# One load for key weights and context of a depth block: four first loads in place of eight, ten warm-ups in place of eleven

**Trace summary.** How to read it: one execution, slowest core, us unless ns; L and a number is a source line. 1 busy time by engine, 2 the same in 40 slices (tenths; PEclk the granted TensorE clock), 3 DMA queues, 4 the chain that set the end, 5 groups by cost and what they waited for, 6 DMA issues and landing times.

```text
span 165.0 us, 2654 instructions; the slowest of 8 cores (164.6 to 165.0 us)
## 1 busy us (share of the span) xinstructions
PE 159.1 (96%) x993; PEld 122.1 (74%) x997; DVE 133.2 (81%) x268; ACT 125.0 (76%) x187; POOL 6.0 (4%) x14
## 2 busy tenths in 40 slices
PE   8999999999999999999999999999999799998992
PEld 2588888889998999899888789999954344443461
DVE  1464799589998899969599797998989989989861
ACT  4262687878896987979968889899999889985100
POOL 1000000000350000000000000040000000000000
PEclk9999999999999999999999999999999999999999
DMA  4999999999127003999000999813500130428533
GB/s 129 224 312 285 318 353 326 335 225 265 55 31 82 0 4 95 272 330 299 33 0 14 280 250 312 268 30 60 147 0 0 38 78 2 81 47 155 98 128 98
DMA packets 14204, 24.99 MB, mean 151 GB/s; under 512 B 7344, under 2 KB 7984, under 8 KB 12656
## 3 DMA queue, kind: packets, MB, share of 16 engines
q1 hardware_dynamic: 13600, 23.84, 50.7%
q0 software_dynamic: 512, 0.92, 4.0%
q10 hardware_dynamic: 80, 0.07, 0.2%
HBM read 21.41 MB, written 0.92 MB: 135 GB/s over the span
## 4 chain that ended last, share of the span: by engine, by line
PE 88%; DMA 6%; ACT 2%; issue 1%; DVE 1%; SPq 0%
PE slot L1151 23%; PE slot L1333 13%; PE slot L1295 6%; PE slot L1350 4%; PE slot L1290 3%; PE slot L1284 3%; PE slot L1285 3%; PE slot L1303 3%; PE slot L1307 3%; PE slot L1304 3%; DMA kv_raw<-in_kvT 3%; DMA hqT<-hq 3%; PE slot L1273 2%; PE slot L1278 2%; PE slot L1274 2%; PE slot L1203 2%
## 5 line engine op out<-in xcount | busy, mean ns | idle before, releaser
L790 ACT ACTIVATE unused<-arrived 128x2048 int8<-128x2048 f32 x12 | 22.9, 1910 | 0.1
L1333 PE MATMUL slot<-up_cut,xqT 128*128 128x512 bf16 x48 | 18.2, 379 | 0.2
L1333 PE MATMUL slot<-gate_cut,xqT 128*128 128x512 bf16 x45 | 17.1, 379 | 1.0 <-ACT xqT L880 1.0
L870 ACT ACTIVATE probs<-slot,negmax 112x750 f32<-112x750 f32 x16 | 14.1, 884 | 3.7 <-DVE negmax L1118 3.6
L1130 DVE TENSOR_TENSOR turned_lo<-slot,turned_hi 128x672 fp32r<-128x672 f32 (+1 forms) x20 | 15.4, 803 | 1.4 <-ACT turned_hi L875 1.0
L1118 DVE TENSOR_REDUCE negmax<-slot 112x1 f32<-112x750 f32 x16 | 14.5, 927 | 0.2 <-PE slot L1290 0.2
L875 ACT ACTIVATE turned_hi<-slot 128x672 fp32r<-128x672 f32 (+1 forms) x20 | 13.0, 693 | 0.7 <-PE slot L1295 0.6
L1130 DVE TENSOR_TENSOR v_lo<-slot,v_hi 128x1024 fp32r<-128x1024 f32 x6 | 7.3, 1225 | 6.4 <-ACT v_hi L875 6.4
L1151 PE MATMUL slot<-wV_hi,kv_lo 128*128 128x512 f32 x30 | 11.9, 397 | 0.0
L1151 PE MATMUL slot<-wV_hi,kv_hi 128*128 128x512 f32 x30 | 11.8, 392 | 0.0
L1151 PE MATMUL slot<-wV_lo,kv_hi 128*128 128x512 f32 x30 | 11.7, 390 | 0.0
(11 more groups left out here) (165 smaller groups left out, 423.2 us busy)
## 6 DMA issues: line engine op xcount, KB each, us to landing
arrived<-in_wffn SPq DMA_DIRECT2D x12, 1024.0 KB, 11.7
kv_raw<-in_kvT SPq DMA_DIRECT2D x4, 375.0 KB, 9.8
wQ_raw<-in_wqT SPq DMA_DIRECT2D x1, 1024.0 KB, 11.2
wO_raw<-in_woT SPq DMA_DIRECT2D x1, 1024.0 KB, 14.1
xln<-in_x SPq DMA_DIRECT2D x2, 448.0 KB, 11.1
x<-in_x SPq DMA_DIRECT2D x2, 448.0 KB, 15.6
x<-in_bo POOLq DMA_DIRECT2D x4, 224.0 KB, 6.9
wK_raw<-in_wkT SPq DMA_DIRECT2D x3, 256.0 KB, 5.5
```

The source lines that it names most:

```text
L790: nc.scalar.activation(unused[:], arrived[:, p, :], ACT.Abs, accum_out=sums[:, m, p:p + 1])\
L870: nc.scalar.activation(probs[:, u[2] % 2, u[3], 0:LK], psum[slot][0:QR, WIDE], ACT.Exp, bias=negmax[:, i:i + 1], accum_out=rowsum[:, i:i + ...
L1333: last = nc.tensor.matmul(u[:, n * BANK:n * BANK + D], xqT[:, k, tile_rows(b)], side(m, k, a[0]), start=k == 0, stop=k == KD - 1)
```

**Timings so far.**

| what | value |
|---|---|
| time, median of 3 runs (lowest) | 167.01 us (166.89 us) |
| the profiled execution's own time; its span | 166.8 us; 165.0 us |
| spans of the 8 cores; granted clock | 164.6 to 165.0 us; 0.997 to 1.0 |
| TensorE (PE) busy | 159.1 us (96%) |
| VectorE (DVE), ScalarE (ACT) busy | 133.2 us (81%), 125.0 us (76%) |
| chain that ended last, by engine | PE 88%, DMA 6%, ACT 2% |
| context loads (kv_raw), 4 issues listed | 9.8 us from issue to landing, median |
| key weight loads (wK_raw), 3 issues | 5.5 us from issue to landing, median |

**Task.**

```python
x = x + xattn(layernorm(x), ctx_768, Wq, Wk, Wv, Wo, bo)
x = x + ffn(layernorm(x), w_gate, w_up, w_down)

# xattn
qp, kp, vp = q @ Wq.T, kv @ Wk.T, kv @ Wv.T          # kv: 750 x 384, Wk: 512 x 384
attn = softmax(einsum('bhqd,bhkd->bhqk', qh, kh) * 128 ** -0.5)
y = einsum('bhqk,bhkd->bhqd', attn, vh) -> (b, lq, 512) @ Wo.T + bo

# ffn, I = 2048
g, u = bitlinear(x, w_gate), bitlinear(x, w_up)      # rows of x to 8 bits, weights to -1, 0, 1 times a scale
y = bitlinear(square(relu(g)) * u, w_down)
```

**Modification.** The host puts the turned key weights and the first item's turned context side by side in one tensor of 384 x 1262, and both stand side by side in SBUF (beside_raw; the low parts share its place). Block 0 is loaded in two parts, 1024 columns (all key weights and 512 of the context) and then 238; blocks 1 and 2 come in one load each. ScalarE now rounds the key weights of block 0 in two halves, behind the first load, and TensorE waits for the first half at the first product and for the second at head 2. In block 1 the weights and both parts of the context wait for the same load. The warm-ups on the second kind of operand go from nine to eight.

```diff
@@ -58,7 +58,7 @@
 
 BY_DMA = tuple(range(LAST))
 
-WARM_UP_ONES, WARM_UP = 2, 9
+WARM_UP_ONES, WARM_UP = 2, 8
 
 HALVED = (0, 1)
 
@@ -352,8 +352,9 @@
         return nc.dram_tensor(name, shape, dt, kind=kind).ap()
 
     x = dram("in_x", (B * LQ, D))
-    kvT = dram("in_kvT", (B, DC, LK))
-    weights_d = {"K": dram("in_wkT", (DC, D)), "Q": dram("in_wqT", (D, D)), "V": dram("in_wvT", (DC, D)),
+    first_d = dram("in_first", (DC, D + LK))
+    later_kvT = dram("in_later_kvT", (B - 1, DC, LK))
+    weights_d = {"Q": dram("in_wqT", (D, D)), "V": dram("in_wvT", (DC, D)),
                  "O": dram("in_woT", (D, D))}
     bo = dram("in_bo", (1, D))
     wffn = dram("in_wffn", (MATS * PIECES, 128, PIECE))
@@ -402,6 +403,8 @@
 
         def weight(n):
             w_hi[n] = sb(f"w{n}_hi", [128, depth[n], D], fp32r)
+            if n == "K":
+                return
             low = place[0]
             w_lo[n] = sb(f"w{n}_lo", [128, depth[n], D], fp32r)
             w_raw[n] = sb(f"w{n}_raw", [128, depth[n], D], at=low)
@@ -415,8 +418,10 @@
         weight("V")
         kv_hi = sb("kv_hi", [128, KC, LP], fp32r)
         low = place[0]
-        kv_lo = sb("kv_lo", [128, KC, LP], fp32r)
-        kv_raw = sb("kv_raw", [128, KC, LP], at=low)
+        beside_lo = sb("beside_lo", [128, KC, D + LP], fp32r)
+        beside_raw = sb("beside_raw", [128, KC, D + LP], at=low)
+        w_lo["K"], kv_lo = beside_lo[:, :, 0:D], beside_lo[:, :, D:D + LP]
+        w_raw["K"], kv_raw = beside_raw[:, :, 0:D], beside_raw[:, :, D:D + LP]
         kv_region = Region(kv_region, place[0] - kv_region)
         k_region = place[0]
         k_hi = sb("k_hi", [128, H, LK], fp32r)
@@ -519,7 +524,7 @@
 
         const_in = sem("const_in")
         const16_in = sem("const16_in")
-        wk_in = [sem(f"wk_in{k}") for k in range(KC)]
+        first_in = sem("first_in")
         w_in = {n: sem(f"w{n}_in") for n in "QO"}
         wv_in = [sem(f"wv_in{k}") for k in range(KC)]
         wk_hi_done = sem("wk_hi_done")
@@ -527,7 +532,6 @@
         w_hi_done = {n: sem(f"w{n}_hi_done") for n in "QVO"}
         lowered_by = {engine: sem(f"lowered_by_{engine}") for engine in LOWERED}
         kv_in = [sem(f"kv_in{k}") for k in range(KC)]
-        kv_first_in = [sem(f"kv_first_in{k}") for k in HALVED]
         kv_first_hi_done = sem("kv_first_hi_done")
         kv_first_vector_hi_done = sem("kv_first_vector_hi_done")
         kv_hi_done = sem("kv_hi_done")
@@ -598,7 +602,7 @@
                 sp.dma_start(w_raw[n][:], weights_d[n].rearrange("(t p) n -> p t n", p=128)).then_inc(w_in[n], 16)
 
             def load_kv(b, k):
-                sp.dma_start(kv_raw[:, k, 0:LK], kvT[b, k * 128:(k + 1) * 128, :]).then_inc(kv_in[k], 16)
+                sp.dma_start(kv_raw[:, k, 0:LK], later_kvT[b - 1, k * 128:(k + 1) * 128, :]).then_inc(kv_in[k], 16)
 
             def load_pieces(m):
                 for p in range(PIECES):
@@ -610,13 +614,12 @@
 
             for k in range(KC):
                 rows = slice(k * 128, (k + 1) * 128)
-                sp.dma_start(w_raw["K"][:, k, :], weights_d["K"][rows, :]).then_inc(wk_in[k], 16)
-                if k in HALVED:
-
-                    sp.dma_start(kv_raw[:, k, 0:CA], kvT[0, rows, 0:CA]).then_inc(kv_first_in[k], 16)
-                    sp.dma_start(kv_raw[:, k, CA:LK], kvT[0, rows, CA:LK]).then_inc(kv_in[k], 16)
+                if k == 0:
+
+                    sp.dma_start(beside_raw[:, k, 0:D + CA], first_d[rows, 0:D + CA]).then_inc(first_in, 16)
+                    sp.dma_start(beside_raw[:, k, D + CA:D + LK], first_d[rows, D + CA:]).then_inc(kv_in[k], 16)
                 else:
-                    load_kv(0, k)
+                    sp.dma_start(beside_raw[:, k, 0:D + LK], first_d[rows, :]).then_inc(kv_in[k], 16)
             for k in range(KC):
                 sp.dma_start(w_raw["V"][:, k, :], weights_d["V"][k * 128:(k + 1) * 128, :]).then_inc(wv_in[k], 16)
             sp.dma_start(xln[:], rows_of(x, 0)).then_inc(xln_in, 16)
@@ -824,13 +827,19 @@
                     .then_inc(converted_by["scalar"], 1)
 
             for k in range(KC):
-                act.wait_ge(wk_in[k], 16)
+                if k == 0:
+
+                    act.wait_ge(first_in, 16)
+                    for n in range(2):
+                        part = slice(n * D // 2, (n + 1) * D // 2)
+                        nc.scalar.activation(w_hi["K"][:, k, part], w_raw["K"][:, k, part], ACT.Copy).then_inc(wk_hi_done, 1)
+                    act.wait_ge(kv_in[k], 16)
+                    nc.scalar.activation(kv_hi[:, k, CA:LK], kv_raw[:, k, CA:LK], ACT.Copy).then_inc(kv_hi_done, 1)
+                    continue
+                act.wait_ge(kv_in[k], 16)
                 nc.scalar.activation(w_hi["K"][:, k, :], w_raw["K"][:, k, :], ACT.Copy).then_inc(wk_hi_done, 1)
                 if k in HALVED:
-                    if k not in HALVED_BY_VECTOR:
-                        act.wait_ge(kv_first_in[k], 16)
-                        nc.scalar.activation(kv_hi[:, k, 0:CA], kv_raw[:, k, 0:CA], ACT.Copy).then_inc(kv_first_hi_done, 1)
-                    act.wait_ge(kv_in[k], 16)
+                    nc.scalar.activation(kv_hi[:, k, 0:CA], kv_raw[:, k, 0:CA], ACT.Copy).then_inc(kv_first_hi_done, 1)
                     nc.scalar.activation(kv_hi[:, k, CA:LK], kv_raw[:, k, CA:LK], ACT.Copy).then_inc(kv_hi_done, 1)
                 else:
                     round_kv(0, k)
@@ -1069,9 +1078,9 @@
                 nc.vector.memset(warm[:, n::2], value).then_inc(warm_set, 1)
             for k in range(KC):
                 if k in HALVED_BY_VECTOR:
-                    dve.wait_ge(kv_first_in[k], 16)
+                    dve.wait_ge(first_in, 16)
                     nc.vector.tensor_copy(kv_hi[:, k, 0:CA], kv_raw[:, k, 0:CA]).then_inc(kv_first_vector_hi_done, 1)
-                dve.wait_ge(wk_hi_done, k + 1)
+                dve.wait_ge(wk_hi_done, k + 2)
                 nc.vector.tensor_tensor(w_lo["K"][:, k, :], w_raw["K"][:, k, :], w_hi["K"][:, k, :].bitcast(fp32),
                                         ALU.subtract).then_inc(wk_lo_done, 1)
                 if k in HALVED_BY_VECTOR:
@@ -1191,7 +1200,7 @@
                     return part["K"][:, k, h_ * HD:(h_ + 1) * HD]
 
                 for k in range(KC):
-                    pe.wait_ge(wk_hi_done, k + 1)
+                    pe.wait_ge(wk_hi_done, k + 2 if k else 1)
                     for first, n in KEYS:
                         if first == 0 and k in HALVED_BY_VECTOR:
                             pe.wait_ge(kv_first_vector_hi_done, HALVED_BY_VECTOR.index(k) + 1)
@@ -1200,6 +1209,8 @@
                         else:
                             pe.wait_ge(kv_hi_done, k + 1)
                         for h_ in range(H):
+                            if (k, first, h_) == (0, 0, H // 2):
+                                pe.wait_ge(wk_hi_done, 2)
                             nc.tensor.matmul(to(h_, first, n), w(w_hi, k, h_), kv_hi[:, k, first:first + n],
                                              start=k == 0, stop=False)
                     pe.wait_ge(wk_lo_done, k + 1)
...
+    first = [np.concatenate([turned(L0_xattn_Wk), kvT[c, 0]], axis=1) for c in range(CORES)]
...
```

More of the change, by code:

```diff
@@ L1465 @@
     shared = {
-        "in_wqT": turned(L0_xattn_Wq), "in_wkT": turned(L0_xattn_Wk),
+        "in_wqT": turned(L0_xattn_Wq),
         "in_wvT": turned(L0_xattn_Wv), "in_woT": turned(L0_xattn_Wo),
@@ L1474 @@
     kvT = np.ascontiguousarray(np.transpose(np.asarray(ctx_768), (0, 2, 1))).reshape(CORES, B, DC, LK)
+    first = [np.concatenate([turned(L0_xattn_Wk), kvT[c, 0]], axis=1) for c in range(CORES)]
     nc = bacc.Bacc("TRN2", target_bir_lowering=False, num_devices=1, dynamic_dma_scratch_size=4096)
     build_program(nc)
-    r = run_bass_kernel_spmd(nc, [{"in_x": rows[c], "in_kvT": kvT[c], **shared} for c in range(CORES)],
+    r = run_bass_kernel_spmd(nc, [{"in_x": rows[c], "in_first": first[c], "in_later_kvT": np.ascontiguousarray(kvT[c, 1:]), **shared} for c in range(CORES)],
                              core_ids=list(range(CORES)))
```

**Effect.** New time over old: 1.0099, so slower.

The changed kernel takes 168.84 us (median of 11 runs, 167.54 to 169.5) against 167.36 us: ratio 1.0099, 95% interval 1.0082 to 1.0117. It is slower by 1%. The 167.36 us is the median of all 11 runs of the kernel before, of which five took 188.97 to 189.42 us, while the ratio compares the changed kernel with the other six alone (166.89 to 167.36 us).

What follows compares the result with a forecast made beforehand. TensorE was taken to bound the kernel. Most of a 0.53 us wait and 0.1 us of earlier start, less 0.1 to 0.2 us at block 1, gave 0.3 us saved: 166.7 us, range 166.1 to 167.5.

Steps and rivals of the forecast that it cites:

- one warm-up less: Before the first keys: dropping one warm-up (0.43 us) allows TensorE to start them at about 5.3 us, 0.1 us earlier.
- the strongest way to slower: First load lands at 5.2 or later, TensorE idles, first four products at low clock: costs 0.8 us, 167.5 us; no separate chance.
- The landing of the joined first load: Start of block 0: the joined load, carrying the same 512 KB as two before, was put at 4.6 to 4.9 us.
- the 5.3 forecast: First keys of block 0: TensorE can start at about 5.3 us, 0.1 us earlier than before.
- The wait for the 238 columns: After four products of block 0: most of a 0.53 us standstill removed, columns landing near 5.9, rounded by 6.3.
- block 1, coming whole: Second block: landed at 8.5, weights and first columns rounded afterwards (0.63 us each), ready at 9.8; 0.1 to 0.2 us lost.
- the forecast gain of 0.3 us: Whole kernel: the sum of gains and losses at the start, 0.3 us saved, passing to the end.
- TensorE sets the end: Whole span: TensorE is busy nearly throughout, its longest later wait 1.0 us, so time saved early reaches the end.

**Why the prediction was wrong.**

The prediction said 0.3 us faster, 166.7 us (166.1 to 167.5). The kernel became slower, 168.84 against 167.36 us, ratio 1.0099.

**The main cause is TensorE's clock.** With one warm-up less and with the first data later on some cores, TensorE stands idle before the first keys (0.18 to 1.93 us on the eight cores of the profiled execution, at most 0.30 in the kernel before), and on one or two cores of eight it then works them at the low level, 1.2 GHz. The metric is the slowest core, so one is enough. In the profiled execution that core idled for 1.93 us, its granted clock was 0.50 from 7 to 10 us, and it needed 4.41 us where another core of the same execution, whose data came 0.17 us later, needed 2.82. From the first product of the second depth block (block 1) on, every core of both kernels took the same 154.7 to 154.9 us, so nothing was lost later. The runs bear it out from both sides. With the joined loads kept and one warm-up put back, the kernel took 167.49 us (ratio 1.0039), and 2 runs of 10 had a core over 166.0 us. With five products more behind the ten warm-ups it took 167.71 us (1.0049) and no core of 32 was over 165.9 us. With the eight loads of before and eight warm-ups in all, none of the loads of the change, it took 168.21 us (1.0088), and the first eight products of the keys took 2.88 us on one of its slow cores and 1.62 on a fast one. With the eight loads and ten warm-ups, 4 runs of 10 had a core at 166.6 to 166.8 us, and of the 20 runs of the kernel before that kept a granted clock near 1, none had one over 165.8. So both parts of the change bring such cores: the missing warm-up alone in 4 of 10 runs, the joined loads alone in 2 of 10, the two together in 9 of 11. The low clock came in two ways. On the traced core of the changed kernel it was high when the keys began and fell at 7 us. With eight warm-ups it had not risen by the end of the warm-ups on either of two cores, and on the slow one it was still low for all of the first eight products.

The Trainium skill (TensorE: Matmul & The Clock Gate, Part 1: The HAM clock gate) puts it as "the default state is throttled, and activity releases the throttle", and says that the moment of release differs from run to run. The traces agree: in one execution of the changed kernel the same eight warm-ups took between 2.83 and 3.62 us on the eight cores, so the clock rose at different moments. Where it rises early, the warm-ups are over early, and the idle time up to the first data is longer by as much.

**The step that failed is the weighing of the idle time.** The prediction took one warm-up less (0.43 us) as free, since the data would be there at 5.3 us. It named the low clock as the strongest way to slower, still low for the first four products, at 0.8 us of cost and 167.5 us, and kept it out of the sum. But the warm-ups can end earlier by more than the one that was taken away: on the core from which the prediction was read, eight of them took 2.83 us where nine had taken 4.04, since the clock rose while they ran, and TensorE then stood idle for 0.82 us. On the slowest core the low clock cost 1.59 us, because not four products but most of two groups of eight ran at half speed, and slow cores came in 9 of 11 runs.

**The second step that failed is reading one core.** The landing of the joined first load was put at 4.6 to 4.9 us, from one core of the kernel before. That core did get it at 4.68. The eight cores got it between 4.68 and 5.99. The kernel before already showed a spread: its first context columns were used from 4.16 to 5.24 us on the eight cores. Over the profiled executions that start with the joined load (four kernels, 32 cores) its first use came at a median of 4.92 us (latest 5.99), over those of three kernels with two loads (24 cores) at 4.76 (latest 5.35). The Trainium skill (DMA: Bandwidth & Descriptors, Why a DMA increments its semaphore by 16 and not by 1) says that a load runs on up to 16 DMA engines that finish independently and counts as done when all have. No run here shows the share of that in the late landings.

**The gain was real and smaller than what was given back.** On the core from which the prediction was read, the keys started at 5.25 in place of 5.43 us, close to the 5.3 forecast. The wait for the 238 columns was to vanish. On this core they landed at 6.16, not at 5.9 as assumed, and TensorE's weight load still waited 0.63 us for them, against 0.53 before; over the eight cores such a wait stood on two, against four before. For block 1, coming whole, 0.1 to 0.2 us of loss were counted from a landing at 8.5. It landed at 9.08, both roundings of 0.63 and 0.61 us followed, and TensorE began block 1 at 10.37, against 10.24 before. It had been 0.34 us ahead in the group of products before that, so block 1 cost 0.47 us. In the two profiled executions this core's span is 165.3 us after and 165.0 before, though after the change all of its keys ran at the high clock: the forecast gain of 0.3 us was a loss of 0.3. The runs agree. The joined loads with eleven warm-ups cost 0.4% (1.0039, interval 1.0009 to 1.007), of which two runs of ten with a slow core are a part; the other eight average 167.45 us, against 167.20 for the kernel before. An estimate from these means: about 0.25 us of the loss belongs to the loads, and the other 1.4 of the 1.65 us (0.99% of 167 us) to the low clock on single cores.

**What held:** TensorE sets the end, and its later waits did not absorb anything (the longest is 1.0 us in both, and the time behind the start of block 1 is the same).

**What stays open:** that the slow cores of the other runs worked the keys at the low clock is argued, since only one execution of each kernel has a trace. Of the 12 cores at 166.6 us or more in the runs of the changed kernel, three have a mean granted clock of 0.990, among them the traced one, whose clock fell and rose again; the other nine have 0.999 to 1.000, as the slow cores of the trace with eight warm-ups. What makes the clock fall or rise late on one core and not on its neighbour with as long an idle time is not shown. Splitting the first load in two brought the context columns to 4.63 to 5.19 us and yet 168.16 us; how much of that is the later start of the second block (10.23 to 10.93 us) and how much the low clock was not separated.

**What to carry to other kernels.**

Warm-up products have to last until the latest core's data is there, not the typical one's: look at the idle time before the first real product on all cores, and count each warm-up taken away as a chance of the low clock on the slowest. Joining loads saves issues, but every consumer then waits for the last byte, and roundings that used to run while data arrived are queued behind it. Read the landing times of all cores before trusting one. More warm-ups are not safe by themselves: fifteen on the kernel's patterned operands ran into a granted clock of 0.84 in all four runs, and ten with five on ones behind them, on another chip, in none.

**What the runs showed of the hardware.**

- On one core an idle time of 1.93 us was followed by 0.6 us of products at a granted clock of 1.00 and then by 0.50 from 7 to 10 us. One of 1.65 us in the same execution was not followed by a low clock (core 1).
- With eight warm-ups, four cores of eight worked the first keys at the low clock, with idle times of 0.8 to 1.4 us before them, and four at the high one, with 0.7 to 1.6 us.
- A core can work the first keys at the low clock while the record shows 1.00 (products of 2.88 us for eight in place of 1.62); the products' own times are the surer sign, and a mean clock of 1.000 excludes nothing.
- Fifteen warm-ups on the kernel's patterned operands came with a mean granted clock of 0.84 on two or four cores in each of four runs (190.19 us); ten of the same and five on ones in none of four (167.71 us). The cause is open. The two were measured on different chips, two of the fifteen were on ones as well, and on the chip of the fifteen the kernel before, with eleven, had such cores in 3 of 23 runs (188.92 to 190.22 us), while on the other chip it had none in 7. The affected cores came in pairs (0 and 1, 2 and 3, or 6 and 7), with the other cores of the die at 1.00.
